# Two attention stages and 23 expert blocks: loops over pairs written out as straight programs

## What was changed

Every loop over pairs in the two attention stages and in the expert blocks, on all five engines, becomes a loop of the program that writes the kernel. Its body is written out with constants. The order of the work on each engine, the buffers and the semaphores stay as they are.

```diff
@@ steps(eng, slot, ph): all engines, both attention stages @@
-            with eng.Fori(0, (STEPS - 2) // 2) as pair:
+            for pair in range((STEPS - 2) // 2):
                 step(2 * pair + 1, 1, (-1, 0, 1))
                 step(2 * pair + 2, 0, (-1, 0, 1))
@@ loads of the attention weights @@
-                with sp.Fori(2, STEPS) as s:
+                for s in range(2, STEPS):
                     sp.wait_ge(c["w_ready"], PROJ * (s + 1))
                     load_w(ph, s + 1)
                     sp.wait_ge(c["wo_ready"], QTILES * (s - 1))
@@ loads and stores of the expert blocks @@
-            with sp.Fori(1, BLOCKS // 2) as pair:
+            for pair in range(1, BLOCKS // 2):
                 for par in range(2):
                     next_block(2 * pair + par, par)
@@ GpSimd, expert blocks @@
-            with pool.Fori(1, BLOCKS // 2) as pair:
+            for pair in range(1, BLOCKS // 2):
                 for par in range(2):
                     pool.wait_ge(weights_loaded[par], 48 * (pair + 1))
                     split_w2(2 * pair + par, par)
@@ TensorE; ScalarE and VectorE have the same two lines with act and dve @@
-            with pe.Fori(0, BLOCKS // 2) as pair:
+            for pair in range(0, BLOCKS // 2):
                 for par in range(2):
                     expert_block(2 * pair + par, par)
```

More of the change, by code:

```diff
@@ L1009, in _ @@
             take_block(0, 0)
-            with act.Fori(0, BLOCKS // 2) as pair:
+            for pair in range(0, BLOCKS // 2):
                 for par in range(2):
@@ L1346, in _ @@
             take_block(0, 0)
-            with dve.Fori(0, BLOCKS // 2) as pair:
+            for pair in range(0, BLOCKS // 2):
                 for par in range(2):
```

## The computation

```python
x = x + layernorm(attn_a(layernorm(x)))        # 16 query heads, 4 key heads, D = 128, rope, causal
x = x + layernorm(ffn(layernorm(x)))
# attn_a(x): h = rmsnorm(x) * w; q, k, v = h @ Wq.T + bq, h @ Wk.T + bk, h @ Wv.T + bv
#            out = softmax(causal(rope(q) @ rope(k).T / sqrt(D))) @ v; return out @ Wo.T
# ffn(x):    h = x + attn_b(rmsnorm(x) * w1)   # 32 query heads, 8 key heads, D = 64, causal
#            return h + moe(rmsnorm(h) * w2)
# moe(t):    8 experts, F = 1024, the two best per token, their shares made to sum to one
#            sum over chosen e of share[e] * ((relu(t @ w1[e]) * (t @ w3[e])) @ w2[e])
```

## The kernel as it stood

| what | value |
| --- | --- |
| time, median of 3 runs | 2187.16 us (2183.95 to 2187.57) |
| span of the profiled execution | 2187.0 us |
| instructions | 42601 |
| busy: TensorE matmul, VectorE, ScalarE, GpSimd | 1854.1, 1709.9, 1251.1, 1185.4 us |
| instruction queues (q14 and q8) | 94 packets, 0.77 MB and 23 packets, 0.38 MB |

### One profiled run, no edit

The page is one execution under the profiler, slowest core; times in us unless marked ns, Lnnn a source line. Parts: engine busy times, 40 slices in busy tenths (PEclk is TensorE's granted clock), DMA queues, the critical chain, the costliest instruction groups (busy, mean ns, idle before and its releaser), DMA issues.

```text
span 2187.0 us, 42601 instructions
## 1 busy us (share of the span) xinstructions
PE 1854.1 (85%) x12142; PEld 1478.9 (68%) x12142; DVE 1709.9 (78%) x3811; ACT 1251.1 (57%) x3537; POOL 1185.4 (54%) x1230
## 2 busy tenths in 40 slices
PE   4899989989999369999999999999842999999980
PEld 3676666666666247776777776767641999999980
DVE  6878878887886688778778788877551989898975
ACT  3655655555555257777777777777611555555540
POOL 4423433433331167767777677777107766666655
PEclk8999999999999789999999999999965999999995
DMA  5100100100010100000100000000005455545523
GB/s 197 39 25 24 48 24 24 38 33 24 24 48 10 39 15 26 26 25 25 43 31 24 25 24 25 24 25 24 11 21 204 174 201 201 197 177 186 184 78 112
DMA packets 83733, 148.25 MB, mean 68 GB/s; under 512 B 4640, under 2 KB 60448, under 8 KB 83232
## 3 DMA queue, kind: packets, MB, share of 16 engines
q1 hardware_dynamic: 80544, 138.71, 18.2%
q0 software_dynamic: 3072, 8.39, 1.2%
HBM read 128.74 MB, written 18.35 MB: 67 GB/s over the span
## 4 chain that ended last, share of the span: by engine, by line
PE 40%; issue 21%; DVE 18%; POOL 10%; ACT 7%; DMA 4%; POOLq 0%; ACTq 0%; SPq 0%; DVEq 0%
PE bank L693 6%; PE bank L668 5%; PE bank L678 5%; DVE gated_lo L1333 4%; DVE w_lo L1317 3%; DMA w_qkv<-wa_in_dram 3%; POOL w_lo L539 3%; POOL times_cos L492 3%; PE bank L785 3%; PE bank L787 3%; PE bank L786 3%; ACT probs L906 2%; PE bank L637 2%; PE bank L638 2%; PE bank L639 2%
## 5 line engine op out<-in xcount | busy, mean ns | idle before, releaser
L906 ACT ACTIVATE probs<-bank,negmax 128x128 f32<-128x128 f32 (+3 forms) x768 | 413.4, 538 | 236.8 <-DVE negmax L1113 224.9
L1125 DVE TENSOR_SCALAR probs<-probs,rinv 128x128 f32<-128x128 f32 (+3 forms) x768 | 491.1, 639 | 0.1
L1113 DVE TENSOR_REDUCE negmax<-bank 128x1 f32<-128x128 f32 (+3 forms) x768 | 364.3, 475 | 142.4 <-PE bank L670 141.1
L917 ACT ACTIVATE probsT<-bank 128x128 f32<-128x128 f32 (+3 forms) x768 | 343.5, 448 | 222.3 <-PE bank L678 207.3
L678 PE MATMUL bank<-identity,probs 128*128 128x128 f32 x1920 | 342.4, 277 | 43.2 <-ACT probsT L917 33.8
L492 POOL TENSOR_TENSOR times_cos<-projected,cosT 128x512 f32<-128x512 f32 x80 | 113.1, 1414 | 341.6 <-ACT projected L889 341.6
L678 PEld LDWEIGHTS bank<-identity,probs 128*128 128x128 f32 x1920 | 207.1, 141 | 100.2 <-issue 46.5
L507 POOL TENSOR_TENSOR q_hl<-projected,ones 64x512 fp32r<-64x512 f32 x126 | 135.6, 1076 | 160.1 <-ACT projected L891 114.4
L539 POOL TENSOR_TENSOR w_lo<-w_qkv,w_hi 128x256 fp32r<-128x256 f32 x200 | 166.0, 830 | 102.1 <-ACT w_hi L864 84.5
L785 PE MATMUL bank<-slot_hi,w_hi 128*128 128x256 f32 x736 | 211.0, 287 | 2.0 <-DVE slot_lo L1308 2.0
L786 PE MATMUL bank<-slot_lo,w_hi 128*128 128x256 f32 x736 | 209.3, 284 | 0.0
(11 more groups left out here) (164 smaller groups left out, 5116.2 us busy)
## 6 DMA issues: line engine op xcount, KB each, us to landing
w_even<-w_in_dram SPq DMA_DIRECT2D x36, 1024.0 KB, 6.9
w_odd<-w_in_dram SPq DMA_DIRECT2D x33, 1024.0 KB, 7.0
w_qkv<-wa_in_dram SPq DMA_DIRECT2D x17, 768.0 KB, 4.3
w_qkv<-wb_in_dram SPq DMA_DIRECT2D x17, 768.0 KB, 4.3
w_o<-oa_in_dram SPq DMA_DIRECT2D x16, 512.0 KB, 3.3
w_o<-ob_in_dram SPq DMA_DIRECT2D x16, 512.0 KB, 3.4
slot_tok<-slot_rows SPq DMA_DIRECT2D x23, 256.0 KB, 9.4
slot_results<-result SPq DMA_DIRECT2D x23, 256.0 KB, 2.2
```

Of the source, the lines that this page charges most:

```text
L906: act.activation(probs[:, i, 0:w], score_bank[u % N_SCORE][:, 0:w], ACT.Exp, bias=negmax[:, i:i + 1], accum_out=rowsum[:, i:i + 1])\
L917: act.activation(probsT[:, j % 2, i, 0:q + 1, q * P:(q + 1) * P], turn_bank[u % N_TURN][:, 0:(q + 1) * P].rearrange("p (k n) -> p k n", n= ...
L1113: dve.tensor_reduce(negmax[:, i:i + 1], score_bank[u % N_SCORE][:, 0:(Q_ORDER[u % QT] + 1) * P], AX_X, ALU.max, negate=True).then_inc(c["m ...
L1125: dve.tensor_scalar(probs[:, i, 0:w], probs[:, i, 0:w], rinv[:, i:i + 1], None, ALU.mult)\
```

## A guess before measuring

TensorE was taken to set the pace almost everywhere, with attention stages as chains between TensorE, VectorE and ScalarE. The terms 5.5 + 1.7 + 2 = 9.2 us gave about 2178 us, range 2164 to 2187 us.

## Measured

About level: a run takes 0.22% more time than it did.

The kernel became slower by 0.2%: 2191.24 us (median of 20 runs, 2186.47 to 2194.26) against 2185.88 us (20 runs, 2181.01 to 2189.98) for the kernel before, measured side by side. The ratio is 1.0022, with a 95% interval of 1.0015 to 1.003.

A forecast was written before the change was run, and what follows sets the result against it.

The forecast's parts named there:

- The step that failed: All loops: the change removes each loop's turn, seven per attention stage and eleven for experts, and register arithmetic; sum 9.2 us.
- The gain that was foreseen for the second stage: Second attention stage: a step with a turn takes 50.22 us, without 49.44; seven turns of 0.78 us give about 5.5 us.
- The term for the projections' weight load: Projections' first weight load, slice from a register: late by 22.5 us in 35 places, a tenth counted, about 2 us.
- 1.7 us by the turns: First attention stage: idle piece of the chain 3.76 us, then 3.52 us; at most 0.24 us per turn, 1.7 in all.
- No gain in the experts: Expert blocks: TensorE busy 200.92 of 210 us, waiting at block ends on data, not the loop; nothing expected.
- The way to the other side that was named: Straight programs fetched while experts' weights move: 25 us lost, 7 won, about 2205 us; slower by over 0.2% had chance 0.14.

## Review

### Why the prediction was wrong

The main cause of the measured outcome: without the register work of its loop, GpSimd reaches one instruction (the subtraction that makes the low part of a query tile) 0.23 us earlier in 14 of the 16 steps of the second attention stage, ahead of a normalisation of probabilities on VectorE instead of behind it. VectorE then takes 1.45 us for it instead of 0.48 us, and each of these steps becomes 0.98 us longer than it need be. With all loops written out and GpSimd held back by 0.28 us at that place (two memsets of one column), the step fell from 50.35 to 49.37 us and the kernel took 2176.77 us; with the written-out kernel's GpSimd loop of that stage alone put back it took 2175.67 us; with that loop alone written out in the kernel before, the time rose to 2195.17 us. The kernel before took 2184.00 us beside these.

- **The forecast of 2178 us, faster by 9.2 us, failed.** The kernel took 2191.24 us, 0.22% more than before, on the other side of the old time and above the range of 2164 to 2187 us. Without the meeting the gain was near the forecast: 7.2 us (2184.00 - 2176.77) with the delay, 8.3 us (2184.00 - 2175.67) with GpSimd's loop put back.
- **The step that failed** is the silent one in "what the change removes ... is the turn of each loop ... and the arithmetic on registers": the arithmetic was counted only as time won, where an engine waits for it. That an engine off the critical path comes earlier by it, and what it then meets, was no term of the sum. In the trace before, the order was decided by 0.12 us (VectorE at 1168.32 us, GpSimd at 1168.44 us), and the pauses of 0.16 and 0.23 us between GpSimd's instructions kept it. Both stand in the trace of the kernel before.
- **What the meeting costs** is on the path nearly whole. Between the two straight kernels, with and without the delay, the second stage takes 857.16 us (from 709.89 to 1567.05 us) and 870.84 us, a difference of 13.7 us; 14 steps at 0.98 us are 13.7 us.
- **The gain that was foreseen for the second stage was there.** A turn was priced at 0.78 us, seven at 5.5 us; a loop of seven pairs turns back six times, as ScalarE's six idle places show, so this price gives 4.7 us. Without the meeting the stage took 857.16 us, 7.0 us less than the 864.19 us of the kernel before, and 857.57 us with GpSimd's loop put back; the 2.3 us beyond the turns were no term of the sum. The change won 7.0 us and lost 13.7 us, and 13.7 - 7.0 is the 6.7 us by which the stage grew (870.84 - 864.19 = 6.65).
- **The term for the projections' weight load**, 2 us as a tenth of 22.5 us in 35 places, was read wrongly. Two of the places (7.6 us) had nothing to do with a loop, as two of 7.2 us are left. Six, 5.0 us in all, follow the turns of the second stage, which had been priced already. The other 27 (9.9 us) lie in the first stage, where TensorE then waited 4.5 us in 14 places for ScalarE. What of this reached the end no run shows by itself.
- **The first attention stage** was to give 1.7 us by the turns. It ended 2.69 us earlier in the profiled run (715.04 us against 717.73 us). What it gains in the whole kernel stays open: in the four profiles of kernels with this stage written out it ended at 715.04, 714.94, 709.89 and 710.17 us, in two with loops at 717.73 and 716.26 us. Its steps last some 43 us where the granted clock fell to 0.5 for 3.4 us in them, and how many do varies from 3 to 5 by profile. Of the other steps the median is 41.64 us before and 41.48 us after, which is an estimated 2.2 us in 14 steps.
- **No gain in the experts** was right: 447.64 us before, 447.34 us after.
- **The way to the other side that was named**, long programs to be fetched while weights move, did not come about: the experts' stage took the same time although the instruction queues moved twice the bytes over the run. The Trainium skill, "Runtime: NRT & Kernel Launch", section "Instruction fetch mechanics", says that straight code is fetched ahead, and that a taken branch breaks this when its target lies outside the two pages held. The trace agrees as far as it goes: ScalarE's six idle places of about 2.2 us were at the turns, and they are gone. Whether the fetch or the loop's register work made them, no run separates.

Why one longer instruction costs nearly all it lasts: TensorE's transposes of probabilities wait for it. Counted from the third of a step's four groups of sixteen products of probabilities and values, three of these transposes begin after 7.86 us before the change (1173.13 - 1165.27), having waited 0.20 us, and after 8.84 us now (1174.05 - 1165.21), having waited 1.19 us. In the traces of all six kernels this wait is 0.20 us in all 14 steps where the normalisation took 0.48 us, and 1.18 to 1.22 us where it took about 1.45 us.

Such a meeting is not always dear. At the split of the key tile, 15.7 us ahead of those products, the kernel before had one that the change ended, because there VectorE came earlier. Before:

```profile
1149.46 5.41 POOL L529 TENSOR_TENSOR k_lo<-projected,k_hi 64x512 fp32r<-64x512 f32 x4
...
1149.58 1.46 DVE L1125 TENSOR_SCALAR probs<-probs,rinv 128x512 f32<-128x512 f32 x1
...
1150.20 0.36 PE L707 MATMUL bank<-wo_hi,oT_hi 128*128 128x256 f32 x1
```

After, with GpSimd again at 1149.46 us:

```profile
1149.23 0.48 DVE L1125 TENSOR_SCALAR probs<-probs,rinv 128x512 f32<-128x512 f32 x1
```

This normalisation took about 1.46 us in the looped steps of the kernel before and 1.52 us in those of the kernel with GpSimd alone written out, and 0.48 us in the same steps of the other four. It was worth about 0.1 us of a step: 49.44 us (no turn) against 49.34 and 49.37 us where neither normalisation was long, and 50.43 us against 50.35 us where the later one was long; the loops of the other engines differ within these pairs too. TensorE had output products in hand there until 1153.15 us.

The Trainium skill, "SBUF — State Buffer", section "Who interferes with whom", says that VectorE in its 2-port modes, which `tensor_scalar` can enter, and GpSimd share a pair of ports as an exclusive lock, and that the order of issue decides who is blocked. The trace agrees: 0.48 us when VectorE began 0.12 us ahead of GpSimd, 1.45 us when it began 0.11 us behind, and GpSimd's two subtractions took 2.86 us behind VectorE and 2.71 us ahead of it. Which mode the instruction ran in, no trace shows.

### What to carry to other kernels

A loop's register instructions are also a delay, and taking them away shifts an engine against the others. Where VectorE and GpSimd both work on memory in a steady pattern, look at which of them begins first in each step, and by how little, before changing the speed of either, and at what TensorE has in hand there: the same lengthening cost 0.98 us of a step at one place and about 0.1 us at another. If a removal of overhead makes a steady step longer, compare starts relative to a common event in the step; a delay of 0.28 us at the right place took the kernel from 0.22% slower than before to 0.34% faster.

### What the runs showed of the hardware that was not expected

- A difference of 0.23 us in GpSimd's start turned an instruction of VectorE's of 0.48 us into one of 1.45 us, in 14 of 16 steps alike.
- In the experts' stage VectorE's busy time fell from 388.72 to 357.85 us and GpSimd's rose from 295.63 to 328.95 us, for the same instructions. That the two engines' meetings turned over the other way there is read from these sums alone. The stage's length didn't change; TensorE was busy for 420 to 424 of its 447 us.
- The first attention stage of the kernels with the same straight programs there ended as much as 5.1 us apart (709.89 and 715.04 us). From its second step to the last but one, counted from one step's normalisation to the next's, in all six profiles the steps of 42.5 to 43.3 us are those in which the granted clock fell to 0.5, the level of 1.2 GHz, for 3.4 us, and the steps of 41.0 to 41.7 us have no such stretch. The first row shows TensorE idle for 2.37 us in one of the long steps of the kernel before, ahead of the output products, the second the stretch of low clock behind it (0.53 is the mean of that window). An idle place of 2.36 to 2.38 us stands there in every step, so why the clock falls in some of them isn't shown:

```profile
275.84 0.39 PE L707 MATMUL bank<-wo_hi,oT_hi 128*128 128x256 f32 x1 [2.37 <-ACT projected L889]
```

```profile
276.85:280.20 3.35, 3.35 (x19) 3.35 (x18) 2.92 (x4) 0.46 (x3) 1.51 (x2) 0.53 0.00 0
```
